# Output product and involution taps inside the experts' block, and six up products ahead of the first down, in a four-layer MetaFormer kernel on Trainium2

### Which function is being tuned?

```python
x = x + _L0_conv_ref(_ln_c(x), ...)          # linear attention
t = t + _L0_ffn_ref(_ln_t(t), ...)           # experts, 256 hidden
x = x + _L1_conv_ref(_ln_c(x), ...)          # similarity
t = t + _L1_ffn_ref(_ln_t(t), ...)           # experts, 128 hidden
x = x + _L2_conv_ref(_ln_c(x), ...)          # Mamba; its last step is
                                             #   out = ym @ proj_w + proj_b
t = t + _L2_ffn_ref(_ln_t(t), ...)           # experts, 256 hidden
x = x + _L3_conv_ref(_ln_c(x), ...)          # involution, doubled
t = t + _L3_ffn_ref(_ln_t(t), ...)           # experts, 256 hidden
```

```python
kern = jnp.einsum('bchw,kc->bkhw', relu(bn(einsum(x, w_reduce))), w_span)
out = jnp.einsum('bckhw,bkhw->bchw', patches, kern)     # 3 x 3 neighbours
```

```python
top_w, top_i = jax.lax.top_k(xf @ Wg + bg, 2)
w_dense = sum(one_hot(top_i, E) * softmax(top_w)[..., None])
for e in range(E):
    h = gelu(xf @ W1[e] + b1[e])
    out = out + w_dense[:, e:e + 1] * (h @ W2[e] + b2[e])
```

### What was edited?

The six edits:

1. `mamba_output()` has no block. It returns lists that `deep_experts("L2")` runs at the head of its block: products 0 to 3, `turn_in(0)`, products 4 to 7. Six banks are in flight for four. VectorE's adds stand between center(0) and invert(0).
2. `involution()` returns its taps in the same way, for `deep_experts("L3")`. Its last image pair is written out with the preparation of tile 0 and the norm of tile 1 between the taps.
3. Six ups (GIVEN) instead of four stand ahead of the first down, up(4) and up(5) behind `transpose(0)` and before `turn_back(1)` (in L3 all six behind the taps). The loops leave out what is given. This holds for L0 too.
4. ScalarE: three Gelus go ahead of bend(0) and square(1) (L0, L2). In L3 the Gelus wait for the last tap (i_done), since H lies over the involution's buffers.
5. `prepare` of TensorE and of ScalarE also takes "up". XS and half of WB get room behind the involution's buffers (`room`), since they are written while taps run.
6. `fill` uses another bank, and L0 has one more of them.

```diff
-            XS, H = a.take(2, T), a.take(HS, R * T)
-            WB, TMP, SUM = a.take(2, G, E * TOK), a.take(2, T), a.take(2, T)
+            H, TMP, SUM = a.take(HS, R * T), a.take(2, T), a.take(2, T)
+            WB1 = a.take(G, E * TOK)
+            a.used = max(a.used, room)
+            XS, WB0 = a.take(2, T), a.take(G, E * TOK)
...
-                    turn_in(0)
-                    fill(UPS * R - 1, 4)
-                    turn_back(0)
-                    fill(UPS * R - 1, 1)
-                    logits(0)
-                    turn_in(1)
-                    for u in range(BAT):
-                        up(u)
-                    transpose(0)
-                    turn_back(1)
+                    if before:
+                        before["tensor"](pe, prepare)
+                    else:
+                        turn_in(0)
+                        fill(UPS * R + 1, 5)
+                        turn_back(0)
+                        fill(UPS * R + 1, 1)
+                        logits(0)
+                        turn_in(1)
+                        for u in range(4):
+                            up(u)
+                        transpose(0)
+                        up(4)
+                        up(5)
+                        turn_back(1)
...
-                                if u < NT * NB:
+                                if GIVEN <= u < NT * NB:
                                     up(u)
...
-                    square(0)
-                    copy(0)
-                    square(1)
-                    bend(0)
-                    for u in range(BAT):
-                        bend_up(u)
-                    rows(0)
-                    copy(1)
+                        square(0)
+                        copy(0)
+                        for u in range(3):
+                            bend_up(u)
+                        bend(0)
+                        square(1)
+                        bend_up(3)
+                        rows(0)
+                        bend_up(4)
+                        bend_up(5)
+                        copy(1)
...
+            FLY = 6
+
+            def tensor(pe, ahead):
...
+                for t in range(4):
+                    product(t)
+                pe.wait_ge(p_done.sem, p_done.at(1))
+                ahead("in", 0)
+                for t in range(4, NT):
+                    product(t)
+                fill(FLY + 1, 3)
+                ahead("back", 0)
+                fill(FLY + 1, 1)
+                ahead("logits", 0)
+                pe.wait_ge(p_done.sem, p_done.at(NT))
+                ahead("in", 1)
...
+                add(0)
+                add(1)
+                ahead("center", 0)
+                add(2)
+                add(3)
+                ahead("invert", 0)
+                for t in range(4, NT):
+                    add(t)
+                ahead("rank", 0)
...
+            def tensor(pe, ahead):
+                def kern(q, n):
...
+                with pe.Fori(0, Q - 1) as q:
+                    for n in range(BOTH):
+                        kern(q, n)
+                ahead("in", 0)
+                for n in range(0, 8):
+                    kern(Q - 1, n)
+                ahead("back", 0)
+                kern(Q - 1, 8)
+                kern(Q - 1, 9)
+                ahead("logits", 0)
+                ahead("in", 1)
+                for n in range(10, 16):
+                    kern(Q - 1, n)
+                ahead("turn", 0)
+                for n in range(16, BOTH):
+                    kern(Q - 1, n)
+                ahead("back", 1)
+                pe.wait_ge(g_rows.sem, g_rows.at(1))
+                ahead("logits", 1)
+                pe.wait_ge(i_scaled.sem, i_scaled.at(Q * BOTH))
+                for u in range(6):
+                    ahead("up", u)
...
+                act.wait_ge(i_done.sem, i_done.at(NT))
+                for u in range(6):
+                    ahead("up", u)
...
+                        half_of(Q - 2 + k, k, h,
+                                ((1, "center", 0), (4, "invert", 0), (10, "rank", 0), (11, "center", 1),
+                                 (13, "weigh", 0), (15, "invert", 1)) if k else ())
...
-        mamba_output()
-        deep_experts("L2")
+        deep_experts("L2", before=mamba_output())
...
-        involution()
-        deep_experts("L3", renorm=True,
+        taps = involution()
+        deep_experts("L3", renorm=True, before=taps, room=taps["room"],
```

More of the change, by code:

```diff
@@ L1036, in store @@
                             .then_inc(stored.sem, 16)
+                    if before and "sync" in before:
+                        before["sync"](sp)
                     spread(0)
@@ L1058, in tile_of @@
                                 .then_inc(e_added.sem, 1)
+                    if before and "gpsimd" in before:
+                        before["gpsimd"](pool)
                     with pool.Fori(0, NT // 2) as i:
@@ L1337, in tile_of @@
                         v.tensor_tensor(tile(X, t), tile(X, t), SUM[:, k, :], ALU.add).then_inc(e_fold.sem, 1)
-                    center(0)
-                    invert(0)
-                    rank(0)
-                    center(1)
-                    weigh(0)
-                    invert(1)
+                    if before:
+                        before["vector"](dve, prepare)
+                    else:
+                        center(0)
+                        invert(0)
+                        rank(0)
+                        center(1)
+                        weigh(0)
+                        invert(1)
                     with dve.Fori(0, NT // 2 - 1) as i:
@@ new lines, in tensor, with product @@
+            def tensor(pe, ahead):
+                def product(t):
+                    if t >= FLY:
+                        pe.wait_ge(p_done.sem, p_done.at(t + 1 - FLY))
+                    nc.tensor.matmul(PS[:, t % FLY, :], w("m_proj"), XN[:, t * T:(t + 1) * T], start=True, stop=True)\
+                        .then_inc(p_out.sem, 1)
+                for t in range(4):
[10 more added lines that the diff above has]
+                ahead("in", 1)
+                for u in range(4):
+                    ahead("up", u)
+                ahead("turn", 0)
+                ahead("up", 4)
+                ahead("up", 5)
+                ahead("back", 1)
+                pe.wait_ge(g_rows.sem, g_rows.at(1))
+                ahead("logits", 1)
@@ new lines, in scalar, with vector, add @@
+            def scalar(act, ahead):
+                ahead("square", 0)
+                ahead("copy", 0)
+                for u in range(3):
+                    ahead("up", u)
+                ahead("bend", 0)
+                ahead("square", 1)
+                ahead("up", 3)
+                ahead("rows", 0)
+                ahead("up", 4)
+                ahead("up", 5)
+                ahead("copy", 1)
+            def vector(dve, ahead):
+                def add(t):
+                    dve.wait_ge(p_out.sem, p_out.at(t + 1))
+                    xt = X[:, t * T:(t + 1) * T]
+                    nc.vector.scalar_tensor_tensor(xt, PS[:, t % FLY, :], w("m_projb"), xt, ALU.add, ALU.add)\
+                        .then_inc(p_done.sem, 1)
+                add(0)
[7 more added lines that the diff above has]
+                ahead("rank", 0)
+                ahead("center", 1)
+                ahead("weigh", 0)
+                ahead("invert", 1)
@@ L2409, in involution @@
+            return {"tensor": tensor, "scalar": scalar, "vector": vector}
         def involution():
@@ new lines, in gpsimd @@
+            def gpsimd(pool):
+                mine = [tap for tap in range(WIN3) if tap not in OWN]
+                with pool.Fori(0, Q) as q:
+                    for h in range(2):
+                        for j, tap in enumerate(mine[1:]):
+                            m = h * NADD + j
+                            pool.wait_ge(i_scaled.sem, i_scaled.at(q * BOTH + (h * WIN3 + tap + 1)))
+                            if j:
+                                pool.wait_ge(i_added.sem, i_added.at(q * (2 * NADD) + m))
+                            nc.gpsimd.tensor_tensor(SUM[:, h, :], SUM[:, h, :], TMP[:, j, :], ALU.add)\
+                                .then_inc(i_added.sem, 1)
```

179 lines of the change are left out of this document (89 added, 90 removed).

### Where does the old version spend its time?

How to read it: one execution, slowest core, us unless ns; L and a number is a source line. 1 busy time by engine, 2 the same in 40 slices (tenths; PEclk the granted TensorE clock), 3 DMA queues, 4 the chain that set the end, 5 groups by cost and what they waited for, 6 DMA issues and landing times. The chain is left out here.

```text
span 1900.8 us, 50638 instructions
## 1 busy us (share of the span) xinstructions
PE 1669.9 (88%) x20814; PEld 763.2 (40%) x20814; DVE 927.7 (49%) x2080; ACT 880.5 (46%) x1185; POOL 520.4 (27%) x692
## 2 busy tenths in 40 slices
PE   7988999998998799789888876799999587799998
PEld 3543333334332333233677762333333232333332
DVE  3455444424765555430566654544442278545442
ACT  3224555554555344444444436255555500355554
POOL 0000222220000154501566652032223056032223
PEclk8898999997999799899899988799999799899999
DMA  5002424220000576257234402223242031242422
GB/s 243 12 12 48 89 46 90 46 44 34 12 1 23 119 152 128 50 199 291 76 96 139 137 34 80 45 54 83 49 86 46 0 34 11 46 95 51 88 65 62
DMA packets 88048, 143.24 MB, mean 75 GB/s; under 512 B 35256, under 2 KB 53816, under 8 KB 87824
## 3 DMA queue, kind: packets, MB, share of 16 engines
q1 hardware_dynamic: 87952, 142.02, 29.3%
HBM read 106.07 MB, written 25.44 MB: 69 GB/s over the span
## 5 line engine op out<-in xcount | busy, mean ns | idle before, releaser
L1213 ACT ACTIVATE ARENA<-PS,W 128x1024 f32<-128x1024 f32 x384 | 408.8, 1110 | 333.9 <-PE PS L1143 233.6
L1057 POOL TENSOR_TENSOR ARENA<-ARENA 128x512 f32<-128x512 f32 x168 | 213.0, 1268 | 776.3 <-DVE ARENA L1329 776.3
L1120 PE MATMUL PS<-ARENA,W 64*128 64x512 f32 x1536 | 367.3, 618 | 10.6 <-ACT ARENA L1213 10.6
L1143 PE MATMUL PS<-ARENA,W 128*64 128x512 f32 x1536 | 350.8, 599 | 21.5 <-DVE ARENA L1329 21.5
L1329 DVE SCALAR_TENSOR_TENSOR ARENA<-PS,W,ARENA 128x512 f32<-128x512 f32 x192 | 144.0, 750 | 331.3 <-PE PS L1143 321.9
L1120 PEld LDWEIGHTS PS<-ARENA,W 64*128 64x128 f32 x1536 | 143.4, 191 | 175.5 <-issue 106.6
L1143 PEld LDWEIGHTS PS<-ARENA,W 128*64 128x64 f32 x1536 | 101.9, 137 | 260.3 <-issue 219.1
L581 POOL TENSOR_TENSOR ARENA<-ARENA 128x512 f32<-128x512 f32 x56 | 71.0, 1268 | 291.1 <-DVE ARENA L913 289.6
L2257 PE MATMUL PS<-ARENA 32*32 32x32 f32 x8448 | 102.7, 196 | 6.1 <-issue 5.9
L751 ACT ACTIVATE ARENA<-PS,W 128x1024 f32<-128x1024 f32 x64 | 68.1, 1110 | 67.6 <-PE PS L655 67.5
L2257 PEld LDWEIGHTS PS<-ARENA 32*32 32x32 f32 x8448 | 92.2, 105 | 9.9 <-issue 6.8
(11 more groups left out here) (242 smaller groups left out, 2265.0 us busy)
## 6 DMA issues: line engine op xcount, KB each, us to landing
ARENA<-scratch_g SPq DMA_DIRECT2D x64, 768.0 KB, 11.6
ARENA<-scratch_g SPq DMA_DIRECT2D x64, 256.0 KB, 5.9
W<-w_dram SPq DMA_DIRECT2D x1, 7307.5 KB, 24.6
ARENA<-XN SPq DMA_DIRECT2D x12, 512.0 KB, 3.8
ARENA<-XN SPq DMA_DIRECT2D x16, 256.0 KB, 11.0
scratch_x<-ARENA SPq DMA_DIRECT2D x8, 512.0 KB, 4.9
scratch_b<-ARENA SPq DMA_DIRECT2D x8, 512.0 KB, 3.5
scratch_z<-ARENA SPq DMA_DIRECT2D x8, 512.0 KB, 3.9
```

The lines of the kernel that those rows point to most:

```text
L1057: nc.gpsimd.tensor_tensor(SUM[:, k, :], SUM[:, k, :], TMP[:, e % 2, :], ALU.add)\
L1120: last = mm(PS[:, (u % UPS) * R + r, :], w(layer + "_w1", b * 128, (b + 1) * 128, half(r)), XS[half(r), t % 2, :], start=True, stop=True)
L1143: last = mm(PS[half(r), out_of(e), :], w(layer + "_w2", b * C, (b + 1) * C), H[:, u % HS, r * T:(r + 1) * T], start=part == 0, stop=part = ...
L1213: f(H[:, u % HS, :], PS[:, at:at + R, :].rearrange("p a b -> p (a b)"), ACT.Gelu, bias=w(layer + "_b1", b, b + 1)).then_inc(e_gelu.sem, 1)
```

### What were the times without the change?

| | |
|---|---|
| three runs | 1904.03, 1907.73, 1909.28 us |
| the profiled execution | 1902.73 us, its span 1900.8 us |
| mean granted TensorE clock | 0.939 |
| TensorE, VectorE, ScalarE, GpSimd busy | 88%, 49%, 46%, 27% of the span |
| L0's experts, head from | 141.0 us |
| L2's output product, head of the experts | 1188.1, 1199.6 us |
| L3's taps, head of the experts | 1521.7, 1614.8 us |

### Did it help?

New time over old: 0.9898, so faster.

| | runs | median us | lowest to highest | ratio to the kernel before | 95% interval |
|---|---|---|---|---|---|
| before | 4 | 1908.51 | 1904.03 to 1911.36 | | |
| changed kernel | 4 | 1886.95 | 1885.56 to 1894.85 | 0.9898 | 0.9864 to 0.9931 |
| changed kernel, later set | 9 | 1887.90 | 1876.54 to 1896.40 | 0.9912 | 0.9886 to 0.9937 |
| before, beside it | 21 | 1905.85 | 1898.07 to 1910.95 | | |

A forecast was written before the change was run, and what follows sets the result against it. TensorE, 88% busy, was taken as the bound, its heads waiting for VectorE and losing clock. Gains of 6.1 (L0), 8.6 (L2) and 7.8 (L3) made 22.5, rounded to 22: 1880.7 profiled, 1886 us on the median's scale; range 1878 to 1896.

The forecast's parts named there:

- The 0.7 for W: L0's head: W, the start of weigh(0), comes 0.7 us earlier because three Gelus go ahead of bend(0).
- W + 9.9: L0's head, also used for L2: first down 9.9 us after weigh(0) starts, between 9.2 (full clock) and 12.4 (half).
- rival 1: All three heads: clock not back before the first down, full stall in L3; gain 15.6 us, time 1892; chance 0.25.
- The sum of 8.6: L2's head with the output product merged: 3.4 us from an earlier weigh(0), plus 15.1 less 9.9 to the first down.
- 14.5 to 15 later: L3: taps end this many us later, from 16.6 us of moved VectorE preparation less 1.5 to 2 saved.
- The stall of 1 us on kern(10): L3's last taps: VectorE waits for TensorE's kern(10), queued behind preparation; 0 to 2.2 us possible, 1 taken.
- my sign of being wrong: Prediction counts as wrong if L3's taps end over 18 us later, or if any tile of the loops gets longer.
- The bounds of L3: L3's gain of 7.8 us given a range of 5.9 to 10.7, by the stall and the clock behind the taps.
- The rule that I left out of the sum: L3: VectorE instructions with two SBUF inputs contend with GpSimd; invert's last steps could cost 1.4 us, not counted.
- Rival 2: All three heads: full clock throughout; gain 26.8 us, time 1881; chance 0.09.
- Rival 3: L0 and L2: gate loads come 2 us late each for the scales, costing 4 us; time 1890; chance 0.08.
- Rival 4: L2 or L3: low clock stays through the first tile, costing up to 33 us; time 1919; chance 0.02.

The follow-up runs named there:

- gelus_late: Changed kernel with ScalarE's old order in L0 and L2, square(1) and bend(0) ahead of all Gelus; 1887.86 us over 4 runs, ratio 0.9907.
- fills_and_steps: Changed kernel with the edits of head_fills and steps_off_pool, plus four unread matmuls before turn_back(1) in L3; 1880.28 us over 6 runs, ratio 0.9873.
- six_ups_only: Kernel before with the new expert function alone; output product and taps keep blocks of their own; 1892.99 us over 10 runs, ratio 0.9932.
- steps_off_pool: Changed kernel with three preparation steps in L3's last image pair moved away from GpSimd's adds; 1885.31 us over 4 runs, ratio 0.9915.
- head_fills: Changed kernel with unread matmuls on old data in three of TensorE's waits in L0's and L2's heads; 1879.06 us over 4 runs, ratio 0.9872.

### Why was the prediction right, and where it was right by luck?

**The sum.** 22.5 was forecast, 16.3 to 18.3 is what the heads show, and 18 to 21.6 what the medians show. The split between L0, L2 and L3 was 6.1, 8.6 and 7.8, and is 4.5, 8.7 and 5.1. That the time came within 1 us of the 1886 (1886.95) is luck: the heads gave 4 to 6 us less than the sum, and of the 21.6 us between the medians of that set 3 are in no head. The expert function and the product's merge worked in the direction given; the merge of the taps did not pay.

**L0: mis-sized at the clock.** The 0.7 for W was right (0.79: W is 13.91 behind the start for 14.70). The term "W + 9.9" was not: it is 11.34, between my 9.9 and the 12.4 of rival 1. I had said half clock at transpose(0), recovered by logits(1). It did recover there (1.00 at 164.70 to 167.50), but fell again for the last ups behind a wait of 1.19. I had counted one loss and there are two. The mean granted clock from turn_in(0) to the first down rose from 0.77 to 0.88. Turn_back and its copy took 1.84 (164.66 to 166.50) for my 1.35.

**L2: right by two errors that cancel.** rank(0) comes 14.6 behind the first product, for 17.5 forecast and 20.5 before. I let all products run at the speed of the earlier trace rows. But in this execution full clock came back sooner, and tile 0 turned 4.9 us behind the first product for my 6.85; that is 1.9 of the 2.9 us. The rest is VectorE, from there to rank(0) in 9.7 us for my 10.6. So W is 19.8 behind the first product and not 22.7. Where the clock came back late in a merged kernel (gelus_late, fills_and_steps), rank(0) came 16.0 and 15.9 behind the first product, 1.3 to 1.4 later. Against the 2.9 stand W to down at 11.8 for 9.9, and downs partly at half clock behind it (in2 is 4.6 behind the down for 3.6). The sum of 8.6 met 8.7, yet neither term was right.

**L3: the moved work was sized right, the gain was not.** The taps end 17.9 later than before against the pair's start (39.62 for 21.74), for 15.7 forecast with the stall: my "14.5 to 15 later" took off 1.5 to 2 us for waits and a slow add that would go. They stayed (1.23 before the last add, 1.15 before; own adds of 1.35 and 1.34 in the pair). The stall of 1 us on kern(10) did not come. Instead there were 2 us in two rows beside GpSimd's adds. Against the taps' own start, the mark of my sign of being wrong, the last tap ends 18.8 us later (106.0 for 87.2, with the 0.95 of the loop). I had called myself wrong above 18, and by that mark the account of L3 was wrong. Behind the taps 7.5 and 8.8 were right for 8. The bounds of L3 add up to 5.8 and 10.5 from the terms that I gave, not 5.9 and 10.7. The deeper miss is where the gain of L3 comes from. I gave it to the merge, by writing 31.4 us of head against 8. But 17.9 of that head only change places on the same engine, and the rest the expert function gives in a block of its own as well (six_ups_only). The preparation stands on VectorE in either place.

**The rule that I left out of the sum.** The rows: L1303 takes 1.25 for 0.23 and L1281 takes 1.12 for 0.17, both beside an add of GpSimd. I had looked only at invert's last step (0.69, as forecast), because it was the large one. The Trainium skill, GPSIMD Engine Reference, "1. Specifications", has two kinds of VectorE instructions in contention with GpSimd: those with two SBUF inputs, and those in a 2-port perf mode, which my prediction left out. The first row agrees with the first kind. The second has a single SBUF input of 128x16, and no trace here shows the mode that it ran in. So it may belong to the second kind, or not. steps_off_pool moved the instructions and both prices went. Other rows of the changed kernel mark the limit. The scales (L1352), with one input from PSUM and one from SBUF, take 0.75 us in the 54 that run beside a GpSimd add and in the 138 that don't. L1274, a reduction with one SBUF input, takes 0.69 in the 19 beside such an add and in the 5 that aren't.

**The rivals.** Rival 1 (no recovery, 15.6 us, 1892) was nearest to what the heads did in size, and wrong in its mechanism, since the clock did come back and was lost again. Rival 2, full clock, needed fills. With them L0's head is 26.93, 6.7 less than before, for its 6.8. Rival 3, late gates, did not happen: the first scales wait for TensorE (2.07 and 3.36 <-PE), not for a DMA. Its slack of one to two us was about right, though: head_fills shortens the heads by 2.2 and 3.0 us and the third scale waits for its DMA. Rival 4 did not happen either: from L3's in2 to the end it is 251.2 before and 251.4 after.

**The loop of the taps.** Up to the last pair the taps take 66.4 in the merged kernels and 65.4 to 65.5 in the others. Up to the last pair there are six halves of nine taps. Each takes 10.8 to 11.0 where the taps have a block of their own. Merged, four take 10.7 and two 11.7. In the two long halves of the changed kernel VectorE's own add starts 0.14 behind a GpSimd add and waits for it; this is the first:

```profile
1540.64 2.61 POOL L2662 TENSOR_TENSOR ARENA<-ARENA 128x512 f32<-128x512 f32 x2 [1.43 <-DVE ARENA L2614]
...
1542.14 1.67 DVE L2628 TENSOR_TENSOR ARENA<-ARENA 128x512 f32<-128x512 f32 x1
```

The second of those GpSimd adds starts at 1542.00. In the other halves this own add starts first and takes 0.75, and the GpSimd add takes 1.60 for 1.27. head_fills has one long half instead of two, and its first tap comes 1 us later, so from the first matmul of the taps it is as long as the others (71.4, and 70.7 in the separate kernels).

**What stays open.** Why only kernels with merged taps have the long halves was not tried. Nor was why the untouched stages move by up to 11 us between runs.

### What carries over to other kernels?

Before a merge of two stages is credited with the time of the second, ask which engine carries it in both places: work that stays on the engine that is the chain is moved, not hidden, and a kernel with that half undone shows it. A wait of TensorE of one to two us can cost as much again in half clock behind it (1.99 and 1.8 us more for ups 4 and 5 in L0); unread matmuls in exactly those waits gave 5 us here, while fills between products that another engine waits for gave most of theirs back. Judge such edits from one mark in the trace to another, since stages that nobody touched move by more than the edit, and look at the granted clock at the first mark: in L2 it alone moved rank(0) by 1.3 us.

### What did the runs show of the hardware that I had not expected?

- The granted clock can be lost twice within one head of 25 us: 0.57 at 160.70 to 164.70 and again at 167.50 to 170.75, with 1.00 between, behind waits of 1.99 and 1.19. The same wait of 1.99 in L2 (1213.50) left the next ups at full speed. In the kernel before, a wait of 2.6 ahead of L2's turn_back(0) left it at 0.65 us in one profile and at 1.06 in the other. The length of the wait alone does not tell.
- A VectorE instruction that meets a running GpSimd add can wait for its end, however small it is: 1.25 for 0.23 (128x64, two SBUF inputs) and 1.12 for 0.17 (128x16, int32, one SBUF input), each ending 0.04 to 0.08 behind the GpSimd add. The taps' own add of 512 columns, where it meets one, ends 0.55 behind it, so it takes 0.74 to 1.68 for 0.69, by how much of the GpSimd add was left. Whoever starts second pays: with VectorE's add first, GpSimd's takes 1.60 for 1.27.
- A stretch that no kernel touches took 1011.0 to 1022.4 us over twelve profiles, and the changed kernel ran from 1876.54 to 1896.40 in nine runs.
